# Most input gates of a selected-cell LSTM made inside the recurrence, and its last 192 columns folded

### What is the reference?

```python
S = 4                                     # sets of weights ("cells"); H = I = 512
g0 = x[:, 0] @ W_ih[0].T + b_ih[0] + b_hh[0]
h, c = _lstm_activate(g0, c0)

def step(carry, x_t):
    h, c = carry
    sel_in = concatenate([h, c, x_t], axis=-1)
    logits = sel_in @ W_sel.T + b_sel
    onehot = one_hot(argmax(logits, axis=-1), S)
    g_all = einsum('bi,sgi->bsg', x_t, W_ih) + einsum('bh,sgh->bsg', h, W_hh) + b_ih + b_hh
    g = einsum('bsg,bs->bg', g_all, onehot)
    h2, c2 = _lstm_activate(g, c)
    return (h2, c2), h2
(_, _), hs = scan(step, (h, c), xs)       # 624 steps
```

### What does the change do?

The first stage makes input gates of the first 157 tokens only, from weights laid out in 64 blocks of 128 outputs (quads). The other 468 tokens are three blocks of 156. In each of the first 64 turns of a block of 78 turns (two steps each), one quad is made for the block after: two float32 products behind the turns of each step, the sum evicted by VectorE after the second step, and every eight quads stored. The weights of a quad come by DMA in two halves, one a step; GpSimd waits for them ahead of a copy of its own.

The last 192 columns of the recurrent product become two sides of 96. Weights of eight columns (zeros beside the two parts of h) put the sides on different rows of one bank, so 64 products of 96 columns take the place of 32 of 192; the eviction is 96 columns wide, and one turn with eight columns of `gsel` serves both sides. The weights on the host are ordered to match, and the normalized tokens (`xt`) have a buffer of their own.

```diff
-def stage_input_gates(nc, xt, wih_in, bias_a_in, bias_b_in, xg):
-    TOKENS = ((0, 209), (209, 208), (417, 208))
+SLOT_GATE = (0, 1, 3, 2)
+QUADS = CELLS * 16
+BLOCKS, BLOCK = 3, 156
+EARLY = N - BLOCKS * BLOCK
+FIRST_COLS = 320
+def stage_input_gates(nc, xt, wih_in, bias_a_in, bias_b_in, bias, scale, xg):
+    STORE = 2 * KC
...
-        w = [sb(f"ig_w{b}", [128, KC, 2 * D]) for b in range(2)]
-        out = [sb(f"ig_out{b}", [128, TOKENS[0][1], 8]) for b in range(2)]
-        ba, bb = sb("ig_ba", [128, CELLS * 16]), sb("ig_bb", [128, CELLS * 16])
+        w = [sb(f"ig_w{b}", [128, STORE, KC, 128]) for b in range(2)]
+        out = [sb(f"ig_out{b}", [128, EARLY, STORE]) for b in range(2)]
...
+                for l in range(groups):
                     if l >= 2:
-                        sp.wait_ge(S["ready"], (l - 1) * len(TOKENS) * STORE)
-                    sp.dma_start(w[l % 2][:], wih_in[s][:, pair * 2 * D:(pair + 1) * 2 * D].rearrange("(c k) g -> k c g", k=128)).then_inc(w_in[l % 2], 16)
+                        sp.wait_ge(S["ready"], (l - 1) * STORE)
+                    sp.dma_start(w[l % 2][:], wih_in[l * STORE:(l + 1) * STORE].rearrange("u k (c m) -> k u c m", c=KC)).then_inc(w_in[l % 2], 16)
...
-                for k, (t, l, s, pair, at, n, c, j) in enumerate(jobs):
-                    if k % (len(TOKENS) * STORE) == 0:
+                for k in range(QUADS):
+                    l, u = k // STORE, k % STORE
+                    if u == 0:
                         pe.wait_ge(w_in[l % 2], 16 * (l // 2 + 1))
                     if k >= 4:
                         pe.wait_ge(S["moved"], k - 3)
-                    for kc in range(KC):
-                        m = nc.tensor.matmul(ps[k % 4][:, 0:n], w[l % 2][:, kc, j * D + c * 128:j * D + (c + 1) * 128], xt[:, kc, at:at + n], start=(kc == 0), stop=(kc == KC - 1))
+                    for c in range(KC):
+                        m = nc.tensor.matmul(ps[k % 4][:, 0:EARLY], w[l % 2][:, u, c, :], xt[:, c, 0:EARLY], start=(c == 0), stop=(c == KC - 1))
...
+                for k in range(QUADS):
...
+                    nc.vector.tensor_scalar(out[l % 2][:, :, u], ps[k % 4][:, 0:EARLY], bias[:, k:k + 1], scale[:, k:k + 1], ALU.add, ALU.mult).then_inc(S["moved"], 1)
...
-def stage_lstm(nc, whh, xg, xsel, pairs, wsel, ident, gsel, hist):
+def stage_lstm(nc, whh, xt, wih_in, bias, scale, xg, xsel, pairs, wsel, ident, gsel, hist):
...
-    FIRST = 5 * 64
+    FIRST, LAST = FIRST_COLS, (D - FIRST_COLS) // 2
+    LEAD = 6
...
+    TURNS, PER, GROUP = BLOCK // UN, KC // UN, 2 * KC
...
-        hpair = sb("h_pair", [128, KC, 6], F16)
...
-        gsb = sb("gate_rows", [128, D])
...
-                with sp.Fori(0, LOOPS) as i:
+                def load_gates(g, token):
+                    for h in range(2):
+                        sp.dma_start(xgb[:, g, h, :].rearrange("p (s e) -> p s e", s=CELLS), xg[:, h, :, ds(token, 1), :].rearrange("s p t e -> p s (t e)")).then_inc(xg_in[g], 16)
+                def load_late(g, quad):
+                    cols = slice(g * PER * 128, (g + 1) * PER * 128)
+                    sp.dma_start(late_w[:, cols], wih_in[ds(quad, 1), :, cols].rearrange("j k m -> k (j m)")).then_inc(late_in[g], 16)
+                def gates_of_next_turn(i, g):
+                    sp.wait_ge(S["xg_used"], i * UN + (g + 1))
+                    load_gates(g, i * UN + (UN + 1 + g))
+                for g in range(UN):
+                    load_gates(g, 1 + g)
+                    load_late(g, 0)
+                sp.sem_inc(S["late_stored"], 16)
+                with sp.Fori(0, BLOCKS) as o:
+                    with sp.Fori(0, QUADS // GROUP) as group:
+                        with sp.Fori(0, GROUP) as u:
+                            quad = sp.snap(group * GROUP + u)
+                            for g in range(UN):
+                                gates_of_next_turn(o * TURNS + quad, g)
+                                sp.wait_ge(S["late_used"], o * (UN * QUADS) + quad * UN + (g + 1))
+                                load_late(g, quad + 1)
+                        sp.wait_ge(S["late_moved"], o * QUADS + group * GROUP + GROUP)
+                        sp.dma_start(xg_groups[ds(group, 1), :, ds(o * BLOCK + EARLY, BLOCK), :].rearrange("q p t e -> p (q t) e"), late_out[:]).then_inc(S["late_stored"], 16)
+                    with sp.Fori(QUADS, TURNS - 1) as r:
+                        for g in range(UN):
+                            gates_of_next_turn(o * TURNS + r, g)
+                    sp.wait_ge(S["late_stored"], o * (2 * QUADS) + (2 * QUADS + 16))
                     for g in range(UN):
-                        sp.wait_ge(S["xg_used"], i * UN + (g + 1))
-                        for h in range(2):
-                            sp.dma_start(xgb[:, g, h, :].rearrange("p (s e) -> p s e", s=CELLS), xg[:, h, :, ds(i * UN + (1 + g), 1), :].rearrange("s p t e -> p s (t e)")).then_inc(xg_in[g], 16)
+                        gates_of_next_turn(o * TURNS + (TURNS - 1), g)
+                with sp.Fori(BLOCKS * TURNS, LOOPS - 1) as i:
+                    for g in range(UN):
+                        gates_of_next_turn(i, g)
+                for g in range(UN):
+                    sp.wait_ge(late_in[g], 16 * (BLOCKS * QUADS + 1))
...
-                    nc.vector.tensor_tensor(hpair[:, :, 2], ok[:], tc[:], ALU.mult).then_inc(S["h_made"], 1)
+                    nc.vector.tensor_tensor(hpair[:, :, LEAD], ok[:], tc[:], ALU.mult).then_inc(S["h_made"], 1)
...
-                    nc.vector.tensor_copy(gsb[:, FIRST:D], psb[:, 0:D - FIRST]).then_inc(S["evac_v"], 1)
+                    nc.vector.tensor_copy(gsb[:, FIRST:], psb[:, 0:LAST]).then_inc(S["evac_v"], 1)
...
-                with v.Fori(0, LOOPS - 1) as i:
+                def turn(i):
                     for q in range(UN):
                         step(i * UN + (q + 1))
                         choose(i * UN + (q + 2))
+                with v.Fori(0, BLOCKS) as o:
+                    with v.Fori(0, QUADS // GROUP) as group:
+                        with v.Fori(0, GROUP) as u:
+                            quad = v.snap(group * GROUP + u)
+                            turn(v.snap(o * TURNS + quad))
+                            v.wait_ge(S["late_stored"], o * (2 * QUADS) + group * 16 + 16)
+                            v.sem_inc(S["seen_v"], 1)
+                            v.wait_ge(S["late_used"], o * (UN * QUADS) + quad * UN + UN)
+                            nc.vector.tensor_scalar(late_out[:, :, ds(u, 1)].rearrange("p t e -> p (t e)"), ps_late[:, 0:BLOCK], bias[:, ds(quad, 1)], scale[:, ds(quad, 1)], ALU.add, ALU.mult).then_inc(S["late_moved"], 1)
+                    with v.Fori(QUADS, TURNS) as r:
+                        turn(v.snap(o * TURNS + r))
+                with v.Fori(BLOCKS * TURNS, LOOPS - 1) as i:
+                    turn(i)
...
-                with g.Fori(0, LOOPS - 1) as i:
+                def turn(i, job):
                     for q in range(UN):
                         k = i * UN + (q + 1)
                         keep(k)
                         g.wait_ge(xg_in[q], i * 32 + 64)
                         g.sem_inc(S["seen_g"], 1)
+                        if job is not None:
+                            g.wait_ge(late_in[1 - q], job * 16 + (16 + 16 * q))
+                            g.sem_inc(S["seen_g"], 1)
                         nc.gpsimd.tensor_copy(xcol[:, q:q + 1], xsel[:, ds(k + UN, 1)]).then_inc(S["kept"], 1)
+                with g.Fori(0, BLOCKS) as o:
+                    with g.Fori(0, QUADS) as quad:
+                        turn(g.snap(o * TURNS + quad), g.snap(o * QUADS + quad))
+                    with g.Fori(QUADS, TURNS) as r:
+                        turn(g.snap(o * TURNS + r), None)
+                with g.Fori(BLOCKS * TURNS, LOOPS - 1) as i:
+                    turn(i, None)
...
-                with pe.Fori(0, LOOPS) as i:
+                def turn_of_two(i, block):
                     for q in range(UN):
...
-                        def products(e, part, c, out, lo, hi):
+                        def first(e, part, c):
                             for j in range(4):
                                 at = e * CELL_COLS + (part * KC + c) * GATES + j * D
-                                m = nc.tensor.matmul(out[32 * j:32 * j + 4, :], hpair[:, c, 2 - 2 * part:6 - 2 * part], whh[:, at + lo:at + hi],
+                                m = nc.tensor.matmul(psg[32 * j:32 * j + 4, e * BANK:e * BANK + FIRST], hpair[:, c, LEAD - 2 * part:LEAD - 2 * part + 4], whh[:, at:at + FIRST],
                                                      start=(part == 0 and c == 0), stop=(part == 1 and c == KC - 1), skip_group_check=True)
                             return m
-                        def first(e, part, c):
-                            return products(e, part, c, psg[:, e * BANK:e * BANK + FIRST], 0, FIRST)
+                        def last(e, side, part, c):
```

(147 more changed lines are left out.)

### What does the profiler show before the change?

One profiled execution on the slowest core, in us unless ns is written; L12 is line 12 of the kernel. 1 busy time (PEld: TensorE's weight loads), 2 busy tenths in 40 slices (PEclk: granted clock), 3 DMA queues, 4 the chain that ended last, 5 costly groups with the idle time before them and its releaser, 6 DMA issues. The chain is left out here.

```text
span 7691.3 us, 485992 instructions
## 1 busy us (share of the span) xinstructions
PE 6237.8 (81%) x209195; PEld 4156.2 (54%) x209195; DVE 2582.5 (34%) x11980; ACT 1699.8 (22%) x8390; POOL 894.9 (12%) x2042
## 2 busy tenths in 40 slices
PE   6857999999998999999788888888888888888741
PEld 5524555555555555555487666666666666666520
DVE  5333444444444422111143222222222222222257
ACT  0122333333333333333100111111111111111111
POOL 0011111111111178100000000000000000000000
PEclk9977878878788899999899999999999999999975
DMA  1021111101101111000032111111111111111100
GB/s 44 0 53 28 28 28 27 28 27 28 27 28 28 28 42 42 7 0 0 14 124 73 7 7 7 7 7 7 7 7 7 7 7 7 7 7 7 20 13 7
DMA packets 753961, 162.32 MB, mean 21 GB/s; under 512 B 700137, under 2 KB 716941, under 8 KB 753892
## 3 DMA queue, kind: packets, MB, share of 16 engines
q1 hardware_dynamic: 702564, 86.79, 7.5%
q0 software_dynamic: 47872, 54.13, 2.6%
q10 hardware_dynamic: 3456, 20.48, 0.6%
HBM read 132.90 MB, written 28.16 MB: 21 GB/s over the span
## 5 line engine op out<-in xcount | busy, mean ns | idle before, releaser
L1674 PE MATMUL ps_rows<-whh,h_pair 128*4 128x320 f16 x34944 | 1305.0, 299 | 86.5 <-issue 2.1
L1073 PE MATMUL ode_busy<-ode_busy_x,ode_busy_w 128*32 128x384 f16 (+2 forms) x17216 | 1155.0, 337 | 22.4 <-issue 14.1
L1674 PEld LDWEIGHTS ps_rows<-whh,h_pair 128*4 128x4 f16 x34944 | 734.8, 84 | 512.8 <-DVE h_pair L1562 157.2
L1067 PEld LDWEIGHTS ode_psa<-ode_a,ode_w2t 128*32 128x32 f32 x19968 | 487.6, 117 | 783.3 <-ACT ode_a L1176 568.7
L1574 DVE COPY gate_rows<-ps_rows_last 128x192 f32<-128x192 f32 x624 | 223.2, 358 | 1711.6 <-PE ps_rows_last L1674 1711.6
L1186 DVE SCALAR_TENSOR_TENSOR ode_part<-ode_b 128x1 f32<-128x1 f32 x624 | 115.0, 184 | 1928.3 <-ACT ode_b L1178 1881.3
L1084 PE MATMUL ode_pso<-whh 125*32 125x170 f32 (+3 forms) x9600 | 681.0, 358 | 24.1 <-issue 22.7
L1067 PE MATMUL ode_psa<-ode_a,ode_w2t 128*32 128x1 f32 x19968 | 626.4, 184 | 59.3 <-ACT ode_a L1170 49.8
L1178 ACT ACTIVATE ode_b<-ode_psa 128x1 f32<-128x1 f32 x2496 | 427.5, 171 | 1024.2 <-PE ode_psa L1067 1021.7
L1609 ACT COPY gate_rows<-ps_rows 128x320 f32<-128x320 f32 x624 | 266.0, 426 | 1675.8 <-PE ps_rows L1674 1675.8
L1674 PE MATMUL ps_rows_last<-whh,h_pair 128*4 128x192 f16 x19968 | 521.8, 246 | 0.0
(11 more groups left out here) (494 smaller groups left out, 9784.3 us busy)
## 6 DMA issues: line engine op xcount, KB each, us to landing
xg_buf<-xg_scratch SPq DMA_DIRECT2D x1248, 16.0 KB, 2.0
split_raw<-in_whh_t SPq DMA_DIRECT2D x64, 256.0 KB, 2.6
ig_w<-in_wih_t SPq DMA_DIRECT2D x8, 2048.0 KB, 11.4
xg_scratch<-ig_out ACTq DMA_DIRECT2D x16, 832.0 KB, 3.5
xg_scratch<-ig_out ACTq DMA_DIRECT2D x8, 836.0 KB, 3.5
whh<-h_scratch SPq DMA_DIRECT2D x105, 62.5 KB, 2.2
h_scratch<-mlp_h SPq DMA_DIRECT2D x40, 125.0 KB, 2.3
whh<-up_scratch,whh POOLq DMA_INDIRECT x208, 5.4
```

Source lines behind the costliest of these rows:

```text
L1067: m = nc.tensor.matmul(ps[32 * j:32 * j + 32, 0:1], w[:, 32 * j:32 * j + 32], col, start=start, stop=stop, skip_group_check=True)
L1073: nc.tensor.matmul(ps_busy[32 * j:32 * j + 32, 0:cols], busy_w[:, 32 * j:32 * j + 32], busy_x[:, 0:cols], start=True, stop=True, skip_grou ...
L1674: m = nc.tensor.matmul(out[32 * j:32 * j + 4, :], hpair[:, c, 2 - 2 * part:6 - 2 * part], whh[:, at + lo:at + hi], start=(part == 0 and c ...
```

### How long did it take before?

| | |
|---|---|
| time, median of 3 runs | 7681.02 us (7669.36 to 7686.19) |
| profiled execution, its time and its span | 7693.06 us, 7691.3 us |
| granted clock of TensorE, mean | 0.91 |
| TensorE products busy | 6237.8 us (81%) |
| VectorE busy | 2582.5 us (34%) |
| ScalarE busy | 1699.8 us (22%) |
| GpSimd busy | 894.9 us (12%) |

### What happened to the run time?

New time over old: 1.758, so slower.

The changed kernel takes 13,521.75 us (median of 10 runs, 13,478.99 to 13,534.7) against 7686.94 us for the kernel before, which ran again beside it: a ratio of 1.758, 95% interval 1.7552 to 1.7608. It was forecast at 7475 us.

The account below looks back on a forecast made before the run. TensorE was taken to bound both the input-gate stage and the recurrence, a strict chain. From 7681 us, less 180 (first stage), plus 15 (late products), less 45 (folded columns): about 7475 us, range 7395 to 7590.

Parts of the forecast that it names:

- The first stage: Input gates on TensorE: 512 passes in place of 1536, 90 us in place of 272, a gain of 180 us.
- The folded columns: Last 192 columns of the recurrent product: net 0.07 us gained in each of 624 steps, 45 us in all.
- the price of the folded columns: TensorE, each step: 64 products of 96 columns in place of 32 of 192, charged 0.1 us.
- The strongest case against: Pairs issue no faster than 23 ns: 0.7 us more a step, 440 us, about 7850 us; slower by over 0.2%: 0.08.
- The late products: Input gates moved behind the last turns of 384 steps, nearly fitting a 0.68 us hole: 0.04 us charged, 15 us in all.
- The copy: Eviction of the last columns, each step: 0.36 us for 192 columns, to lose 0.1 us.
- the last turns: TensorE, end of each step: six become three, 0.29 us to about 0.22.
- some 10 ns a pair: TensorE issue rate for weight load and product, read as possible from 20 short loads in 0.27 us.

### Why was the prediction wrong?

The prediction was 7475 us and the kernel took 13,521.75 us. The main cause is TensorE's instruction memory. The folded columns put 64 products where 32 were, in four copies, one for each set of weights, in each of the two steps that the loop unrolls. The loop grew from 594 to 848 products, stopped fitting, and was fetched again on each of its 312 passes: the queue that brings instructions moved 2801 packets, 45.89 MB, against 43 packets in the kernel before, which fetched none in 3000 us of its recurrence. The kernel before with only its TensorE loop unrolled to four steps, same work, went from 7695 to 11,424 us with 1910 packets; the whole change with two of the four copies cut (steps of those two cells run with another cell's weights), so that the loop had 480 products, took 7446.53 us with 62 packets.

- **The step that failed.** It was the price of the folded columns, 64 products of 96 columns for 32 of 192: "I charge 0.1 us" a step. It counted what 64 products cost in the array and at issue, and nothing for the place that the instructions take. The strongest case against, "if a pair of weight load and product can't be issued faster", was also one of issue rate, and gave only 7850 us. What happened cost 9.6 us a step, 4.4 packets of some 2.2 us. The profile before held the hint: its instruction queue had moved only 0.70 MB in a run of nearly 490,000 instructions, so the loops ran from TensorE's instruction memory, and the diff doubled the 128 products that make the last columns in each step of the loop.
- **What the gaps cost, and what the clock added.** TensorE's waits for no visible releaser add to 4349 us of the 5975 us by which the recurrence grew. The rest, some 1600 us, fits TensorE's own products at a lower clock: over the recurrence they were busy for 4480 us at a granted clock of 0.59, and as many passes, within 0.1%, for 2736 us at 0.99 in the kernel with two copies cut. The clock was low in both kernels that fetched on every pass (0.65 in the one with four steps in its loop), where TensorE stood idle between its groups.
- **The first stage was right.** It was forecast at 90 us and took 86 us, against 272 us before.
- **The late products were nearly right.** The input gates made behind the turns of a step were charged 0.04 us. With the last columns left as they were before the change, a step with late products took 4.91 us, as before: they cost nothing. That kernel took 7565.88 us, 0.9837 of before. What the sum lacked there was some 70 us at the changes between the loops into which the recurrence was split, where single steps took 6 to 13 us and instruction packets arrived.
- **The folded columns gained more than forecast, once their loop stays in memory.** Forecast: 45 us gained, 0.07 us a step. With two of the four copies cut, so that the loop is small enough with the fold and without it, the fold gained 7508.62 - 7446.53 = 62 us, 0.10 us a step. The charge of 0.1 us was too high: the 64 products took 0.85 us against 0.83 us for 32, and the 0.10 us more of their weight loads lay under them. The copy lost 0.10 us, as forecast, and the last turns 0.05 us. The reading "some 10 ns a pair" was below its own row, 0.27 us for 20 loads or 13.5 ns each; measured were 13 ns.

The Trainium skill's page "Runtime: NRT & Kernel Launch", section "Instruction fetch mechanics", says that TensorE's instruction memory holds 128 KiB, 2048 instructions, and is refilled in blocks of 16 KiB. This case agrees with the block: 45.89 MB in 2801 packets is 16.4 KB a packet. It agrees with the size as far as the runs reach: a loop of 598 products came in some 6.3 packets when it was entered, 103 KB, and stayed, while one of 848 took 8.8 packets a pass, some 145 KB, and didn't. The same section also says that only two such lines are kept, a count that it takes from 32 KiB, and that no instruction cache gains from spatial locality. By two lines the loop of 594 products would be fetched on every pass; in the kernel before it made no fetch in 600 steps, so the measurement differs and decides: a loop of that size stays. Its warning that a taken branch to a line that isn't there stalls until it is fetched agrees with the gap of 1.19 us behind the choice of the cell in the trace after; the longer ones, 2.44 and 2.93 us, lie in straight code. Where the limit lies between 598 and 848 products was not tried.

### What carries over to other kernels?

Before a change that multiplies instructions inside a loop, count the loop's body in all its copies (unrolled steps times branches) and look whether the instruction queue is silent in that stretch; a loop that fits costs no fetch, and one that doesn't pays on every pass, by the packets for its whole body, here 2.0 to 2.2 us a packet, the slower clock included. Idle time put down to "issue", at places that wait for nothing, together with thousands of instruction packets, is the mark of it. Then make the body smaller, by fewer unrolled steps or fewer copies, and look where the branches for that end up: one step in the loop, with branches in place of the second copy, removed the fetches and still took 7819 us, with 354 us of waits at the first products of a step, in and behind the branch that opens it.

### What did the runs show that was not expected?

- The size of the effect: the same products in a loop of four steps in place of two made a step 10.90 us long in place of 4.92 us.
- A fetched pass costs about in proportion to its packets, 2.0 us each at 3.0 a step and 2.2 us each at 4.4 a step. The packets go with all products in the body, 8.8 for 848 and 12.0 for 1188, though only one of four copies is executed in each step: the copies that aren't needed seem to be fetched with the rest.
- Splitting one loop into several costs a fetch at each change: the long steps there add some 74 us in all with 598 products in the body, 51 us with 480 and 30 us with 358.
- Sixty-four pairs of weight load and product of 96 columns take 0.83 us at full clock, 13 ns a pair.
